# First expert stage and spectral planes in a new order: transforms on 64 rows, scaling in column halves, a sigmoid in the scale

**Profile.** How to read it: one execution, slowest core, us unless ns; L and a number is a source line. 1 busy time by engine, 2 the same in 40 slices (tenths; PEclk the granted TensorE clock), 3 DMA queues, 4 the chain that set the end, 5 groups by cost and what they waited for, 6 DMA issues and landing times.

```text
span 1203.0 us, 23260 instructions
## 1 busy us (share of the span) xinstructions
PE 955.5 (79%) x6425; PEld 655.0 (54%) x6425; DVE 896.3 (75%) x1435; ACT 845.7 (70%) x1590; POOL 728.6 (61%) x803
## 2 busy tenths in 40 slices
PE   4999999979999999956536788778788888877323
PEld 3676776757776777732212665555555655555101
DVE  2777777648888888846563588888888788888655
ACT  3777777656777777746664678888887788888220
POOL 4565565426888888860111778887787788887011
PEclk9999999999999999976757799998997899999656
DMA  4433333214444434329101222222222222211370
GB/s 98 89 72 79 78 70 87 53 45 91 95 93 90 96 87 104 66 50 134 13 3 29 52 54 53 52 61 52 57 63 46 47 63 56 52 44 36 68 104 5
DMA packets 297632, 77.80 MB, mean 65 GB/s; under 512 B 292682, under 2 KB 297208, under 8 KB 297592
## 3 DMA queue, kind: packets, MB, share of 16 engines
q1 hardware_dynamic: 296360, 76.68, 30.8%
q0 software_dynamic: 512, 0.53, 0.2%
q10 hardware_dynamic: 720, 0.12, 0.1%
HBM read 51.85 MB, written 25.43 MB: 64 GB/s over the span
## 4 chain that ended last, share of the span: by engine, by line
PE 45%; DVE 19%; ACT 13%; issue 13%; POOL 5%; SPq 2%; DMA 1%; ACTq 1%; DVEq 1%; POOLq 0%
PE bank L715 6%; PE bank L690 6%; PE bank L667 5%; PE bank L700 5%; DVE bank L1519 4%; PE bank L785 3%; PE bank L621 3%; DVE bank L1522 3%; ACT zone L1002 3%; DVE zone L1522 3%; PE bank L756 3%; PE bank L855 2%; PE bank L657 2%; PE bank L676 2%; PE bank L686 2%
## 5 line engine op out<-in xcount | busy, mean ns | idle before, releaser
L496 POOL TENSOR_TENSOR zone<-zone 128x1024 f32<-128x1024 f32 x64 | 121.4, 1897 | 150.0 <-DVE zone L1350 150.0
L864 PE MATMUL bank<-zone,ident 128*128 128x256 f32 x384 | 112.2, 402 | 22.6 <-DVE zone L1519 17.0
L480 POOL TENSOR_TENSOR zone<-zone 128x512 f32<-128x512 f32 x96 | 100.1, 1042 | 41.1 <-ACT zone L932 31.7
L855 PE MATMUL bank<-Wgblk,zone 128*128 128x128 f32 x768 | 124.4, 311 | 0.0
L1519 DVE TENSOR_TENSOR bank<-zone,bank 128x256 f32<-128x256 f32 (+1 forms) x224 | 112.4, 502 | 9.0
L855 PEld LDWEIGHTS bank<-Wgblk,zone 128*128 128x128 f32 x768 | 104.8, 212 | 24.8 <-issue 24.8
L488 POOL TENSOR_TENSOR zone<-zone 128x512 f32<-128x512 f32 x96 | 99.8, 1040 | 22.1 <-ACT zone L950 16.7
L1318 DVE TENSOR_REDUCE zone<-bank 128x8 f32<-128x1024 f32 x64 | 78.1, 1221 | 33.8 <-PE bank L690 33.8
L864 PEld LDWEIGHTS bank<-zone,ident 128*128 128x128 f32 x384 | 70.1, 195 | 54.5 <-DVE zone L1519 38.7
L1348 DVE TENSOR_REDUCE zone<-zone 128x8 f32<-128x1024 f32 x64 | 77.9, 1216 | 28.2 <-ACT zone L995 28.2
L715 PEld LDWEIGHTS bank<-zone 128*64 128x64 f32 x1024 | 55.4, 138 | 61.7 <-ACT zone L1002 38.7
(11 more groups left out here) (229 smaller groups left out, 2547.0 us busy)
## 6 DMA issues: line engine op xcount, KB each, us to landing
zone<-in_x SPq DMA_DIRECT2D x128, 128.0 KB, 2.4
zone<-x_d SPq DMA_DIRECT2D x128, 128.0 KB, 2.4
xn_d<-zone SPq DMA_DIRECT2D x64, 128.0 KB, 2.0
zone<-xn_d SPq DMA_DIRECT2D x64, 128.0 KB, 2.4
x_d<-zone SPq DMA_DIRECT2D x64, 128.0 KB, 2.1
out<-zone SPq DMA_DIRECT2D x64, 128.0 KB, 2.1
zone<-in_L_ffn_weight SPq DMA_DIRECT2D x4, 1024.0 KB, 10.1
zone<-in_L_ffn_weight SPq DMA_DIRECT2D x8, 512.0 KB, 12.2
```

The costliest lines, as they stand in the source:

```text
L480: nc.gpsimd.tensor_tensor(flat(r.dst[m]), flat(r.src[m]), across(r.stats[m][:, 1, :]), ALU.subtract)\
L496: nc.gpsimd.tensor_tensor(prob[m], prob[m], den[m][:, 1, :].unsqueeze(2).broadcast_to([P, K, P]), ALU.mult)\
L855: mm = nc.tensor.matmul(sigma[:, t, i * P:(i + 1) * P], xT[m][:, i * P:(i + 1) * P], Wgblk[:, t, :], start=False, stop=i == G - 1)
L864: mm = nc.tensor.matmul(mixed[:, o * K * CH:(o + 1) * K * CH], w[:, :], products[:, i, :], start=sign == 0, stop=sign == 1)
```

**Starting point.**

| what | value |
|---|---|
| time, median of 3 runs | 1214.5 us (1211.99 to 1216.31) |
| the profiled execution's own time | 1204.81 us |
| span of its profile | 1203.0 us |
| PE / DVE / ACT / POOL busy | 79% / 75% / 70% / 61% |
| granted TensorE clock, mean | 0.912 |
| first expert stage and planes, about | 547 to 654 us of the span |

**Computes.**

```python
x = x + _L0_conv_ref(_ln_c(x), ...)            # masked attention over rows and over columns
t = _to_tokens(x)
t = t + _L0_ffn_ref(_ln_t(t), ...)             # first expert stage
x = _from_tokens(t, x)
x = x + _L1_conv_ref(_ln_c(x), ...)            # gated scan, 16 steps, with two spectral planes
t = _to_tokens(x)
t = t + _L1_ffn_ref(_ln_t(t), ...)             # second expert stage

def _L0_ffn_ref(x, gate_w, gate_b, weight1, weight2):      # x (2, 16384, 64), 32 experts, K = 8
    probs = jax.nn.softmax(jnp.einsum('bsd,ed->bse', x, gate_w) + gate_b, axis=1)
    vals, idx = jax.lax.top_k(probs.transpose(0, 2, 1), K)
...
    gathered = jnp.take_along_axis(x, flat_idx[:, :, None], axis=1).reshape(Bn, K, E, Dn)
    pooled = jnp.einsum('bked,bke->bed', gathered, topv)
...
    h = jax.nn.gelu(jnp.einsum('ebd,edh->ebh', h, weight1), approximate=False)
...
    out = jnp.einsum('ebh,eho->ebo', h, weight2)
...
    outputs = outputs.at[jnp.arange(Bn)[:, None], flat_idx].add(weighted)

def _L1_conv_ref(x_ri, Wf, bf, Wi, bi, Wd, bd, A_real, A_imag, B_real, B_imag):
    A_f = _pad_and_fft(A_real, A_imag, h, w, k)   # 32 channels of 7x7 taps to 128x128 planes
    B_f = _pad_and_fft(B_real, B_imag, h, w, k)
...
    mag = jnp.sqrt(Ar ** 2 + Ai ** 2 + 1e-08)
    scale = 0.95 * jax.nn.sigmoid(mag) / (mag + 1e-08)
    Ar = Ar * scale
    Ai = Ai * scale
...
    (h_r, h_i), _ = jax.lax.scan(step, h0, None, length=T)
```

**Change tried.** The column DFT of a chunk becomes four matmuls on 64 rows each instead of two on 128, two chunks share one row-DFT copy, and one copy of 128x1024 takes a chunk out of PSUM. All A chunks are done before the softmax sums; B chunks 8 to 11 are transformed in the middle of the expert stage and 12 to 15 within the convolution's first step. The scale is computed in two halves of 64 columns (sigmoid, Ln, Exp and one product instead of Exp, add, product, Ln, Exp), and the scaling of A and of the squared plane moves into the convolution's first three steps. The loads of the convolution no longer wait for the planes. In both expert stages the DMAs that merge the halves are issued before the loads of the second layer's weights; the bias parts and the magnitude sum move to other places on VectorE; one warming matmul instead of three is left in the first stage.

```diff
 EARLY, LATE = 15, 39
-EXPERT_LOADS = 9
+FIRST_LOADS, SECOND_LOADS = 3, 6
...
-        p3 = ew1.rearrange("p a h -> p (a h)").rearrange("p (v c) -> p v c", c=CH)
...
         words = Amag[:, :, :].rearrange("p v c -> p (v c)")
...
+                sp.wait_ge(s["ffn_v"], FFN_V * f + ffn_v("low_i"))
+                for dst, src in ((v16[:, TOP:], top), (i16[:, TOP:], pack[:, 0:TOP])):
+                    sp.dma_start(dst, src[B * E:P]).then_inc(s["merged"], 16)
+                sp.wait_ge(s["ffn_v"], FFN_V * f + ffn_v("low_s"))
+                sp.dma_start(sums2[:, 1, :], pack[B * E:P, TOP:]).then_inc(s["sums_in"], 16)
...
-                                     weight2[f][:, o:o + P // 2, :].rearrange("e p o -> p e o")).then_inc(s["ew_in"], 16)
+                                     weight2[f][:, o:o + P // 2, :].rearrange("e p o -> p e o")).then_inc(s["ew2_in"], 16)
                 for b in range(B):
-                    sp.dma_start(ebias[b * E:(b + 1) * E, :], weight2[f][:, HID, :]).then_inc(s["ew_in"], 16)
-                sp.wait_ge(s["ffn_v"], FFN_V * f + ffn_v("peak"))
-                for dst, src in ((v16[:, TOP:], top), (i16[:, TOP:], pack[:, 0:TOP]), (sums2[:, 1, :], pack[:, TOP:])):
-                    sp.dma_start(dst, src[B * E:P]).then_inc(s["merged"], 16)
...
                 sp.wait_ge(s["scattered"], 16 * LANES * (f + 1))
...
-            sp.wait_ge(s["plane_v"], 5)
             pipeline(sp, conv1, -5, 2, 26, NG)
...
-                pool.wait_ge(s["ew_in"], 16 * EXPERT_LOADS * (f + 1))
+                for i in range(2):
+                    pool.wait_ge(s_rst[i], 32 * (NG // 2) * (f + 1))
+                pool.wait_ge(s["logits"], NG * (f + 1))
                 nc.gpsimd.memset(pooledZ, 0.0).then_inc(s["ffn_p"], 1)
                 pool.wait_ge(s["ffn_v"], FFN_V * f + ffn_v("row_at1"))
-                for i in range(2):
...
-                    pool.wait_ge(s["planes"], 1)
+                    pool.wait_ge(s["planes"], 2)
...
-                    pool.wait_ge(s["planes"], 1)
-                    pool.wait_ge(s["plane_sb"], CHUNKS * 2)
+                    pool.wait_ge(s["plane_sb"], CHUNKS)
...
+                    if st.turn is None:
+                        pool.wait_ge(s["planes"], 1)
...
+            def dft_rows(k):
+                i = k // (CHUNKS // 4)
+                if k >= 2:
+                    pe.wait_ge(s["dft_sb"], k - 1)
+                for j in range(2):
+                    c = (2 * k + j) % (CHUNKS // 2) * CHUNK
+                    mm = nc.tensor.matmul(bank[:, k % 2, j * N:(j + 1) * N], taps[i][:, c:c + CHUNK, :].rearrange("p c q -> p (c q)"),
+                                          basis, start=True, stop=True)
+                mm.then_inc(s["dft_ps"], 1)
...
+            def dft_columns(n):
+                pe.wait_ge(s["dft_sb"], n // 2 + 1)
                 if n >= 2:
-                    pe.wait_ge(s["dft_sb"], n - 1)
-                nc.tensor.matmul(bank[:, n % 2, 0:N], taps[i][:, c:c + CHUNK, :].rearrange("p c q -> p (c q)"), basis,
-                                 start=True, stop=True).then_inc(s["dft_ps"], 1)
-
-            def dft_columns(n):
-                pe.wait_ge(s["dft_sb"], n + 1)
+                    pe.wait_ge(s["plane_sb"], n - 1)
                 for r in range(2):
-                    q = 2 * n + r
-                    if q >= 4:
-                        pe.wait_ge(s["plane_sb"], q - 3)
-                    nc.tensor.matmul(bank[:, 2 + q % 4, :], half_dft[n % 2], dft[:, r, :], start=True, stop=True)\
-                        .then_inc(s["plane_ps"], 1)
+                    for t in range(2):
+                        q = slice(t * 2 * SLOT, (t + 1) * 2 * SLOT)
+                        to = bank[:, 2 + 2 * (n % 2) + t, :].rearrange("p (c r v) -> p r c v", c=2, r=2)[:, r]
+                        mm = nc.tensor.matmul(to, half_dft[n // 2 % 2][q, n % 2, :], dft[q, r, t * 2 * N:(t + 1) * 2 * N],
+                                              start=True, stop=True)
+                mm.then_inc(s["plane_ps"], 1)
...
-                    planes(0, CHUNKS // 2)
-                    pe.wait_ge(s["plane_sb"], CHUNKS)
+                    dft_rows(0)
+                    for k in range(CHUNKS // 4):
+                        dft_rows(k + 1)
+                        dft_columns(2 * k)
+                        dft_columns(2 * k + 1)
                 for op, src in (("row", row_f), ("topv", topv)):
...
+                    if f == 0 and op == "row":
+                        dft_columns(CHUNKS // 2)
+                        dft_columns(CHUNKS // 2 + 1)
+                        dft_rows(CHUNKS // 4 + 1)
...
+                if f == 0:
+                    dft_columns(CHUNKS // 2 + 2)
+                    dft_columns(CHUNKS // 2 + 3)
+                    dft_rows(CHUNKS // 4 + 2)
+                for _ in range(WARM if f else 1):
...
-                pe.wait_ge(s["ew_in"], 16 * EXPERT_LOADS * (f + 1))
+                pe.wait_ge(s["ew_in"], 16 * FIRST_LOADS * (f + 1))
...
+                pe.wait_ge(s["ew2_in"], 16 * SECOND_LOADS * (f + 1))
...
                 if f == 0:
-                    planes(CHUNKS // 2, CHUNKS)
-                    pe.wait_ge(s["plane_sb"], 2 * CHUNKS)
+                    dft_columns(CHUNKS - 4)
+                    dft_rows(CHUNKS // 2 - 1)
+                    for n in range(CHUNKS - 3, CHUNKS):
+                        dft_columns(n)
...
+                if st.turn is None:
+                    pe.wait_ge(s["plane_sb"], CHUNKS)
...
+            def half_copy(k):
+                act.wait_ge(s["dft_ps"], k + 1)
+                if k >= 2:
+                    act.wait_ge(s["plane_ps"], 2 * k - 2)
+                nc.scalar.activation(half_dft[k % 2].rearrange("p j v -> p (j v)"), bank[:, k % 2, 0:2 * N],
+                                     ACT.Identity).then_inc(s["dft_sb"], 1)
+
+            def plane_copy(n):
+                i, c = n // (CHUNKS // 2), n % (CHUNKS // 2) * CHUNK
+                act.wait_ge(s["plane_ps"], n + 1)
+                nc.scalar.activation(quad[:, 2 * i:2 * i + 2, :, c:c + CHUNK],
+                                     bank[:, 2 + 2 * (n % 2):4 + 2 * (n % 2), :].rearrange("p t (c r v) -> p r v (t c)", c=2, r=2),
+                                     ACT.Identity).then_inc(s["plane_sb"], 1)
...
                         nc.scalar.activation(v, v, ACT.Identity, scale=-1.0).then_inc(s["taps"], 1)
-                    for n in range(CHUNKS // 4):
-                        transformed(n, CHUNKS // 2)
+                    half_copy(0)
+                    for k in range(CHUNKS // 4):
+                        half_copy(k + 1)
+                        plane_copy(2 * k)
+                        plane_copy(2 * k + 1)
                     exps_summed()
-                    for n in range(CHUNKS // 4, CHUNKS // 2 + 1):
-                        transformed(n, CHUNKS // 2)
+                    act.wait_ge(s["plane_sb"], CHUNKS // 2)
+                    act.wait_ge(s["ffn_a"], ffn_a("exp1"))
+                    done("top_at")
+                    magnitude("re2", p1, Are[:, :, :], ACT.Square)
+                    magnitude("im2", p2, Aim[:, :, :], ACT.Square)
                 else:
...
                 nc.scalar.activation(ebest, best, ACT.Exp, bias=nbest[:, 0:1]).then_inc(s["ffn_a"], 1)
                 nc.scalar.activation(emax[:, 0:2], sums2[:, :, 0], ACT.Exp, bias=nbest[:, 0:1]).then_inc(s["ffn_a"], 1)
                 if f == 0:
-                    act.wait_ge(s["plane_sb"], CHUNKS)
-                    act.wait_ge(s["ffn_a"], ffn_a("exp1"))
-                    done("top_at")
-                    nc.scalar.activation(p1, Are[:, :, :], ACT.Square).then_inc(s["plane_a"], 1)
-                    nc.scalar.activation(p2, Aim[:, :, :], ACT.Square).then_inc(s["plane_a"], 1)
+                    plane_copy(CHUNKS // 2)
...
+                        plane_copy(n)
+                    half_copy(CHUNKS // 4 + 2)
                 done("centred")
                 nc.scalar.activation(esq, erow, ACT.Square).then_inc(s["ffn_a"], 1)
...
+                    act.wait_ge(s["plane_v"], plane_v("sum"))
+                    magnitude("ln0", part(p2, 0), part(p1, 0), ACT.Ln, bias=1e-8)
...
                 if f == 0:
-
-                    act.wait_ge(s["plane_v"], 1)
-                    nc.scalar.activation(p2, p1, ACT.Ln, bias=1e-8).then_inc(s["plane_a"], 1)
-                    act.wait_ge(s["plane_a"], 3)
-                    nc.scalar.activation(p2, p2, ACT.Exp, scale=0.5).then_inc(s["plane_a"], 1)
+                    magnitude("ln1", part(p2, 1), part(p1, 1), ACT.Ln, bias=1e-8)
+                    for h in range(2):
+                        act.wait_ge(s["plane_a"], plane_a(f"ln{h}"))
+                        magnitude(f"mag{h}", part(p2, h), part(p2, h), ACT.Exp, scale=0.5)
...
                 if f == 0:
+                    for h in range(2):
+                        act.wait_ge(s["plane_a"], plane_a(f"mag{h}"))
```

(144 more changed lines are left out.)

23 lines of the change are left out of this document (8 added, 15 removed).

**Effect.** Run time went down by 2.5%.

| | before | after |
|---|---|---|
| time, median | 1215.4 us (1211.99 to 1216.92, 4 runs) | 1183.34 us (1176.90 to 1193.93, 4 runs) |
| ratio | | 0.9749, 95% interval 0.9699 to 0.9799 |
| span of the profile | 1203.0 us | 1181.6 us |
| granted TensorE clock, mean of the profiled execution | 0.912 | 0.903 |

What follows compares the result with a forecast made beforehand. One serial path, ended by the planes, was taken to bound the kernel between attention and the convolution's steady groups. 33 us won less 8 charged, plus 2 in the second expert stage: 1214.5 - 27 = 1187.5; predicted 1188 us, range 1179 to 1201.

Steps and rivals of the forecast that it cites:

- the path is held by the planes: Between attention and the convolution's steady groups: one serial path binds, ended by the planes; first sums start at 654.1 us.
- the token update 15 us earlier, 5 by the merge and 10 by bias parts and scales: First expert stage: token update at about 606 instead of 621.0, 5 us from the merge, 10 from bias parts and scales.
- loads at 618, first sums at 621, 33 us earlier: Start of the convolution: scatter lasts 12 us after the update, loads go at about 618, first sums 621 instead of 654.1.
- 8 us come back in the first steps, from scalings, squared plane and B copies placed there: Convolution's first three steps: scaled planes, squared plane and four B copies, partly hidden behind gate matmuls, are charged 8 us.
- 2 us in the second expert stage: Second expert stage: earlier merge gives about 2 us, after a charge for gathers sharing the DMA engines with weights.
- The feared case: Late softmax sums, starved gathers, non-overlapping 64-row matmuls and stalled first steps cost over 33 us: about 1221 us; slower 0.04.

**Why the prediction was right.**

The change took 1215.4 us to 1183.34 us (ratio 0.9749, 0.9699 to 0.9799). Forecast were 1188 us and a range of 1179 to 1201.

**The main cause.** Before, the convolution's first sums (654.1 us) ended a chain of planes: the scale was made in turns by ScalarE and VectorE until 624.1, eight B chunks followed on TensorE and ScalarE until 649.7, and VectorE stood 13.2 us for them, then wrote the squared plane for 4.4. After, all of this but four chunks, the scaling of A and the squared plane lies ahead of the loads: the scale is finished at 616.3, ScalarE idles 8.8 us and VectorE 5.4, and a load releases the first sums at 621.7. The first sums come 32.4 us earlier. This splits into 13.0 by the token update (621.0 to 608.0), 4.9 between the update and the first load (15.6 to 10.7: 2.3 since the load waits only for the scatter, 2.6 since the scatter itself takes 9.5 us instead of 12.1), and 14.5 between the first load and the first sums (17.5 to 3.0). Of them 7.6 go back by the second group, so 24.8 remain, and the second expert stage adds 2.3. That is 27 us between points that the traces share. The two traces end only 21.4 us apart, as the groups between, which are the same code, took 5.3 us longer after in stretches at a lower granted clock. The medians lie 32 us apart, and executions at equal mean clock 28 to 32; what makes up the 1 to 5 us above 27 no trace here shows.

**The token chain pays only once the planes are out of the way.** Shortening the token chain in the kernel before (bias parts and scale products moved on VectorE, nothing else) brought its update 9.2 us nearer to the pooled rows and the first sums not at all (64.9 us from the pooled rows instead of 64.7). By the same edit the scale came 2.0 us later, so this is good to about 2 of the 9.2 us. In the kernel after, putting 8.4 us of VectorE work back into the token chain made the update 7.0 and the first sums 8.1 us later. With the planes out of the way the token chain, its scatter and the loads are the path. This last kernel, its update at 615.0 instead of 621.0, still reached the second sigmoid 17.4 us before the kernel before did. No run took the planes alone off the path. An estimate from these numbers: if every microsecond of the token chain counts once they are off it, the 24.8 us are 13 of token chain and some 12 of planes, and the 13 need the planes moved first.

**Step: the path is held by the planes.** Right, as above.

**Step: the token update 15 us earlier, 5 by the merge and 10 by bias parts and scales.** The sum was near (13.0), but by luck: the 5 us of the merge did not arrive, and 4.4 us that were not counted took their place. The gathers start 4.1 us earlier (575.65 against 579.75), yet the pooled rows begin at 590.1 against 589.4: the early merge gave nothing net by that point. Two things ate it. All eight A chunks now stand in front of the softmax sums, which start at 564.5 instead of 560.2:

```profile
560.16 3.71 ACT L1121 ACTIVATE zone<-logits,zone 128x4096 bf16<-128x4096 f32 x1
```

```profile
564.48 3.71 ACT L1162 ACTIVATE quad<-logits,zone 128x4096 bf16<-128x4096 f32 x1
```

And the row gathers share the DMA engines with 2 MB of weights: 7.0 us from issue to landing instead of 2.5. Putting the merge back behind the weights made the stretch from the search to the pooled rows 1.9 us longer, so that is its own worth here, by one trace. The Trainium skill (DMA: Bandwidth & Descriptors, on arbitration in the section on queues, rings and completion order) says that an SDMA engine takes turns between its queues packet by packet; the 7.0 against 2.5 us agree, though no trace here shows the turns themselves. What was not counted is the magnitude sum: moved in front of the gathered rows it leaves the chain (4.4 us). The update lay 31.6 us behind the pooled rows and now lies 17.9 behind them: VectorE lost 4.4 us of magnitude sum and 10.6 of bias parts and scale there, and got 1.3 of waiting for the second layer's matmuls.

**Step: loads at 618, first sums at 621, 33 us earlier.** Measured 618.7, 621.7 and 32.4. That they agree so closely is luck as well: the update came 2 us after the forecast 606, and from it to the first load it took 10.7 us instead of the 12 taken over from before, whose last scatter DMA lasted 4.08 us beside VectorE's scaling and lasts 0.97 now.

**Step: 8 us come back in the first steps, from scalings, squared plane and B copies placed there.** Right in size: 3.7 at the first sigmoid, 7.6 at the second. With all plane work finished ahead of the convolution the first sums were 7.3 us later and the second sigmoid 0.7 us earlier, total 1185.63 against 1183.34 us: the overlap of planes and first groups, the most visible part of the change, is worth nothing that these runs show.

**Step: 2 us in the second expert stage.** Measured 2.3 (67.5 to 65.2 us). The chain of waits shows 6.1 us won ahead of the gather, where the merge DMAs no longer queue behind the weights' issue, and 3.6 lost on the gather (6.1 us instead of 2.5 from the last issue), which leaves 2.5 at the pooled rows. The gather before, then after:

```profile
1168.79 2.51 DMA zone<-out,zone
```

```profile
1143.64 6.10 DMA zone<-out,zone
```

**The feared case,** that what the change adds would cost more than it wins. Two parts of it happened and are priced above: softmax sums pushed back by the A chunks (4.3 us) and gathers slowed by the weights (4.5 us). A third was the 64-row matmuls not overlapping. They do: two chunks in 2.05 us, and 3.72 with the same columns on all 128 rows, 1.8 times as long. The Trainium skill (TensorE: Matmul & The Clock Gate, Part 3) states that matmuls on different row groups run concurrently; the trace agrees. This matters only since the A chunks stand ahead of the softmax sums: with 128 rows the second sigmoid came 8.6 us later. The last part, in-order engines stalled by planes in the first steps, was the 7.6 us.

**Four B chunks moved into the middle of the stage** give nothing either: at its end they fit into ScalarE's idle time (first sums 0.0, second sigmoid 0.6 us earlier). The wait for scatter and loads (13.7 us from the update to the first sums) hides what fits into it. The scalings and squared planes, 13.4 us of VectorE ahead of the first sums, did not fit: they moved the first sums by 7.3 us, and the first two groups, freed of them, made that good.

**Left open:** why some executions, and most of those of the kernel before with VectorE's new order (median 1232.41 us, where 1215.4 was expected), run more of the convolution at the lower clock.

**What to carry to other kernels.**

Find what releases the first instruction of the next stage, and take everything off that chain; here it was a preparation that had nothing to do with the tokens, and shortening the tokens' own chain alone moved nothing. Then look at the new chain at once: a wait for a store and a load hides any preparation that fits into it, so such a piece need not be interleaved further; here even the pieces that did not fit cost no more in front of the next stage than inside its first steps. When a small DMA is taken out from behind a large one, price what the large one now delays.

**What the runs showed of the hardware.**

- Single executions of one kernel, at different mean granted clocks, differed by more than most parts of the change: 1204.8 us at 0.912 and 1225.9 at 0.892 before, 1176.9 at 0.912 and 1193.9 at 0.893 after. The profiled execution before was near its best, so the pair of traces (21.4 us apart) understates the 32 between the medians. The clock in a trace belongs beside every total.
- While VectorE multiplies half planes, both factors in SBUF, GpSimd's centring of 128x512 took 2.68 us instead of 1.05. VectorE's two halves took 5.33 us together where such products take 4.45 without GpSimd (8.89 for four). Each waited for the other in turn: GpSimd, begun 0.5 us after VectorE's first half, ended 0.9 us behind it, and VectorE's second half took 3.13 us where the first took 2.28.

```profile
622.33 5.33 DVE L1367 TENSOR_TENSOR quad<-quad,logits 128x2048 f32<-128x2048 f32 x2
```

```profile
624.52 3.13 DVE L1367 TENSOR_TENSOR quad<-quad,logits 128x2048 f32<-128x2048 f32 x1
```

```profile
622.83 2.68 POOL L501 TENSOR_TENSOR zone<-zone 128x512 f32<-128x512 f32 x1 [5.38 <-ACT zone L971]
```

The Trainium skill (SBUF — State Buffer, Who interferes with whom) has this rule, that a VectorE instruction with two inputs in SBUF and a GpSimd instruction that reads SBUF exclude each other for the whole instruction; the lines agree with it.

- A scatter DMA that GpSimd issues beside such VectorE instructions is held up too. Alone its instruction takes 0.96 to 1.00 us. The last one of the kernel before began at 628.98, inside VectorE's first scaling (627.79 to 632.22), and took 4.08 us. With all plane work finished ahead of the convolution the last two took 2.15 and 2.90 us. Each of the three ended 0.8 to 0.9 us behind the VectorE instruction in which it had begun.

```profile
612.37 2.15 POOL L560 DMA_INDIRECT x_d<-zone  x1 [1.48 <-DMA x_d<-zone]
616.02 2.90 POOL L560 DMA_INDIRECT x_d<-zone  x1 [1.50 <-DMA x_d<-zone]
```
